# GATv2 layers on one core: the edge sort and the first projection are rearranged

### What is the reference?

```python
h = maximum(layernorm(x), 0)
def gatv2(x, src, dst, Ws, bs, Wd, bd, attn):
    fs = (x @ Ws + bs).reshape(-1, H, D)
    fd = (x @ Wd + bd).reshape(-1, H, D)
    e = leaky_relu(fs[src] + fd[dst], 0.2)
    logits = einsum('ehd,hd->eh', e, attn)
    m = segment_max(logits, dst)
    ex = exp(logits - m[dst])
    alpha = ex / segment_sum(ex, dst)[dst]
    return elu(segment_sum(alpha[:, :, None] * fs[src], dst))
g = layer_norm(gatv2(h, ..., attn1) + h, ln1_w, ln1_b)
out = x + layer_norm(gatv2(g, ..., attno), lno_w, lno_b)
```

### What does the change do?

- Destinations are cast to 16-bit floats, written to memory and broadcast from there, in four parts that all fit beside each other; before, they were broadcast as 32-bit integers into two buffers. The weights are asked for once x has landed.
- The rank comparisons are unrolled, all after the offset tables, with products and subtractions of the projection set between them on VectorE (`weighed`, `below_hi`, `below_mid`). GpSimd has no part in the sort or the projection of layer 0 any more. The bias is added by a one-row matmul.
- Source and destination are packed as (destination + 1) x 1024 + source. The left one-hot is written as f32 already times this value, and one f32 matmul per tile permutes it; `dcol1` and both scaling steps go. The packed values are taken apart by a mask and a shift.
- The permutation matmuls stand between the weight rows k of the blocks F2, F3 and F4.
- A diagonal table of 8 pieces is written by one instruction instead of 8.

The diff, without declarations, with "..." where lines are left out:

```diff
-PT = TU // NB
+VW = 1024
-PART = {("F", 0): 0, ("F", 1): 1, ("F", 2): 2, ("F", 3): 3, ("F", 4): 4}
+BESIDE = [("F", 2), ("F", 3), ("F", 4)]
+STEPS = len(BESIDE) * KC
+def chunk_of(i):
+    return range(i * (TU - UP) // STEPS, (i + 1) * (TU - UP) // STEPS)
...
         @block.sync
-            drow(0)
             for b in range(NB):
                 ...
                 sp.dma_start(h0[0:n, b, :], x[b * P:b * P + n, :]).then_inc(s_x, 16)
-            drow(1)
-            for c in range(2, CHUNK):
-                sp.wait_ge(s_rank, (c - 1) * CTU)
-                drow(c)
+            sp.wait_ge(s_row16, 1)
+            sp.dma_start(dst16.rearrange("(a q p) -> q a p", a=2, p=TE), row16).then_inc(s_dst16, 16)
+            sp.wait_ge(s_dst16, 16)
+            for c in range(CHUNK):
+                sp.dma_start(dst_row[:, c * CE:(c + 1) * CE], row(dst16)[:, c * CE:(c + 1) * CE].partition_broadcast(TE)
+                             ).then_inc(s_drow[c], 16)
...
         @block.gpsimd
-            def permute(c):
-                    ...
-                    pool.tensor_tensor(perm_l[j][2], perm_l[j][0], dcol1[:, bass.ds(t, 1)].to_broadcast([TE, P]),
-                                       ALU.mult).then_inc(s_scaled1, 1)
-            def project(layer):
-                ...
+            def project():     # layer 1 only
+                ...
         @block.scalar
-                    if layer == 0 and i + 1 < len(PROJ) and PROJ[i + 1] in PART:
-                        ...
-                        permute(PART[PROJ[i + 1]])
-            def permute(c):
-                    ...
-                    act.activation(perm_l[j][1], perm_l[j][0], ACT.Copy,
-                                   scale=scol[:, bass.ds(t, 1)]).then_inc(s_scaled0, 1)
             loads = weights(0)
+            act.wait_ge(s_x, NB * 16)
             next(loads)
             small_rows(0)
         @block.vector
+            dve.tensor_copy(row16, raw[:, 0:2, :]).then_inc(s_row16, 1)
...
+            link(dve.tensor_scalar(val[:, :], dcol[:, :], 1.0, float(VW), ALU.add, ALU.mult))
+            dve.tensor_tensor(val[:, :], val[:, :], scol[:, :], ALU.add)
...
+            def ranks(r0, r1):
+                for t in range(r0, r1):
+                    if t % CTU == 0:
+                        dve.wait_ge(s_drow[t // CTU], 16)
+                    if t % 2 == 0 and t >= UE:
+                        dve.wait_ge(s_rank, t - UE + 2)
+                    dve.scalar_tensor_tensor(eqj[:, t % UE, :], dst_row[:, t * TE:(t + 1) * TE], dcol[:, t:t + 1],
+                                             ltmask[0:TE, 0:TE], ALU.is_equal, ALU.mult,
+                                             accum_out=rank[:, t:t + 1]).then_inc(s_rank, 1)
+            def weighed(u):
+                if u == 0:
+                    dve.wait_ge(s_attn, 1)
+                dve.wait_ge(s_pe, PROJ.index(("DF"[u // NB], u % NB)) + 1)
+                if u:
+                    dve.wait_ge(s_fu, u)
+                dve.tensor_tensor(utmp[:, :], ftile[u % 2][:, 0:D], attn_row[:, :], ALU.mult).then_inc(s_um, 1)
+            def below_hi(b):
+                f, o = ftile[b % 2], b * FW
+                dve.wait_ge(s_hi, b + 1)
+                dve.tensor_tensor(f[:, :], f[:, :], FD[0][:, o:o + FW], ALU.subtract).then_inc(s_r1, 1)
+            def below_mid(b):
+                f, o = ftile[b % 2], b * FW
+                dve.wait_ge(s_mid, b + 1)
+                dve.tensor_tensor(FD[2][:, o:o + FW], f[:, :], FD[1][:, o:o + FW], ALU.subtract).then_inc(s_fd, 1)
-            ranks(0)
...
             def set_diag(g):
-                for q in range(QG):
-                    last = dve.tensor_tensor(...)
+                dve.tensor_tensor(...).then_inc(s_diag, 1)     # all QG pieces
-            ranks(1)
+            ranks(0, 20)
+            weighed(0)
             select(0)
             set_diag(2)
             select(1)
             set_diag(3)
-            ranks(2)
+            ranks(20, 40)
+            below_hi(0)
+            weighed(1)
+            ranks(40, 60)
+            below_mid(0)
+            below_hi(1)
+            weighed(2)
             select(2)
             set_diag(4)
             select(3)
-            ranks(3)
+            ranks(60, 80)
...
+            ranks(110, 135)
+            below_mid(3)
+            below_hi(4)
+            ranks(135, TU)
+            below_mid(4)
+            weighed(5)
...
+            for t in range(TU):
+                if t >= UP:
+                    dve.wait_ge(s_permd, t - UP + 1)
+                dve.tensor_scalar(perm_l[t % UP], iota_h[0:TE, 0:P], hif[:, 0, t:t + 1], val[:, t:t + 1],
+                                  ALU.is_equal, ALU.mult)
+                dve.tensor_scalar(perm_r[t % UP], iota_h[0:TE, 0:T], hif[:, 1, t:t + 1], None,
                                   ALU.is_equal).then_inc(s_perm, 1)
+                if t in behind:
+                    weighed(behind[t])
+            weighed(2 * NB - 1)
...
         @block.tensor, project()
                             for c0, c1 in ((0, 512), (512, D)):
                                 last = pe.matmul(o[:, c0:c1], hT[:, k, b * P:(b + 1) * P], ...)
+                            if beside:
+                                beside(BESIDE.index((kind, b)) * KC + k)
+                        if layer == 0:
+                                pe.matmul(o[:, 0:512], ones[0:1, :], bias[v][0:1, 0:512], start=False, stop=True)
+                            last = pe.matmul(o[:, 512:D], ones[0:1, :], bias[v][0:1, 512:D], start=False, stop=True)
...
-                    pe.wait_ge(s_scaled0, t + 1)
-                    pe.wait_ge(s_scaled1, t + 1)
-                    for v in range(2):
-                        last = pe.matmul(ps_perm[:, v * T:(v + 1) * T], perm_l[j][1 + v], perm_r[j], ...)
+            def permute(tiles_of):
+                for t in tiles_of:
+                    pe.wait_ge(s_perm, t + 1)
+                    pe.matmul(ps_perm, perm_l[t % UP], perm_r[t % UP], start=False, stop=False,
+                              skip_group_check=True).then_inc(s_permd, 1)
...
-            project(0, 9)
+            project(0, 9, PROJ.index(BESIDE[0]))
+            pe.wait_ge(s_sel, Q // QG)
+            pe.matmul(ps[:, 512:1024], zeros[:, 0:P], zeros[:, :], start=True, stop=True, skip_group_check=True)
+            project(0, PROJ.index(BESIDE[0]), beside=lambda i: permute(chunk_of(i)))
+            permute(range(TU - UP, TU))
```

### What did one profiled run look like?

How to read it: one execution, slowest core, us unless ns; L and a number is a source line. 1 busy time by engine, 2 the same in 40 slices (tenths; PEclk the granted TensorE clock), 3 DMA queues, 4 the chain that set the end, 5 groups by cost and what they waited for, 6 DMA issues and landing times.

```text
span 1589.8 us, 28549 instructions
## 1 busy us (share of the span) xinstructions
PE 1098.3 (69%) x5253; PEld 616.0 (39%) x5254; DVE 1076.6 (68%) x4222; ACT 634.7 (40%) x1883; POOL 978.1 (62%) x1115
## 2 busy tenths in 40 slices
PE   0465788566666663399999579756766661599982
PEld 0343243333333331266666345433333331355551
DVE  5699888467777777688888742344555554888834
ACT  0322566266666665111111432333444441244433
POOL 0042676288888886288888514488888884255520
PEclk9988667688988897599999789988898996799996
DMA  6310100499999999488888410599999998000001
GB/s 186 123 56 31 60 18 14 162 199 193 208 206 206 209 209 197 143 291 290 290 289 290 127 60 11 116 188 197 209 209 209 209 209 212 4 1 0 0 20 48
DMA packets 70282, 234.38 MB, mean 147 GB/s; under 512 B 9355, under 2 KB 9355, under 8 KB 69342
## 3 DMA queue, kind: packets, MB, share of 16 engines
q0 software_dynamic: 59616, 193.12, 55.2%
q1 hardware_dynamic: 5714, 27.21, 4.6%
q10 hardware_dynamic: 4896, 13.37, 2.7%
HBM read 227.74 MB, written 5.93 MB: 147 GB/s over the span
## 4 chain that ended last, share of the span: by engine, by line
PE 35%; POOL 21%; DVE 13%; DMA 12%; issue 12%; ACT 3%; DVEq 1%; another core or an unknown queue 1%; POOLq 1%; ACTq 0%; SPq 0%
POOL R L489 15%; PE ps L1292 14%; DMA R<-fs_table,edge_ix 9%; PE ps L1227 8%; PE ps L1300 7%; POOL edge_ix L488 5%; DMA R<-in_dst 2%; DVE eqj L819 2%; PE ps L1336 2%; PE ps L1321 2%; DVE R L866 1%; ACT R L612 1%; DVE R L916 1%; DVE h L1100 1%
## 5 line engine op out<-in xcount | busy, mean ns | idle before, releaser
L489 POOL DMA_INDIRECT R<-fs_table,edge_ix x486 | 667.3, 1373 | 113.8 <-issue 72.0
L1255 PE MATMUL ps<-FD,R 128*128 x1944 | 418.0, 372 | 205.0 <-ACT R L612 193.7
L1255 PEld LDWEIGHTS ps<-FD,R 128*128 (+1 forms) x1944 | 209.7, 108 | 413.5 <-issue 342.8
L979 DVE SCALAR_TENSOR_TENSOR R<-R,attn_row 128x768 f32<-128x768 f32 x162 | 155.3, 959 | 172.8 <-DMA R<-fs_table,edge_ix 172.8
L612 ACT ACTIVATE R<-ps 128x776 f32<-128x776 f32 x324 | 250.8, 809 | 25.7 <-PE ps L1255 18.7
L1292 PE MATMUL ps<-R 128*128 128x512 f32 (+2 forms) x972 | 225.2, 395 | 2.3 <-DVE R L1060 2.3
L990 DVE SCALAR_TENSOR_TENSOR R<-R,attn_row 128x96 f32<-128x96 f32 x972 | 186.1, 254 | 0.0
L1292 PEld LDWEIGHTS ps<-R 128*128 128x128 f32 x972 | 146.5, 193 | 81.7 <-issue 81.7
L488 POOL COPY edge_ix<-srcs 128x2 int32 (+1 forms) x243 | 163.4, 672 | 9.0 <-ACT R L612 8.5
L1063 DVE TENSOR_TENSOR R<-R 128x768 f32<-128x768 f32 x162 | 156.3, 965 | 6.1 <-DMA R<-fs_table,edge_ix 5.3
L521 POOL TENSOR_TENSOR R<-R 128x128 bf16<-128x128 bf16 x162 | 82.7, 510 | 101.6 <-DVE R L1068 100.8
(11 more groups left out here) (240 smaller groups left out, 1302.0 us busy)
## 6 DMA issues: line engine op xcount, KB each, us to landing
R<-in_dst SPq DMA_DIRECT2D x4, 2441.4 KB
R<-fs_table,edge_ix POOLq DMA_INDIRECT x486, 7.9
R<-dl_rows SPq DMA_DIRECT2D x3, 1728.0 KB, 10.9
fs_table<-ftile SPq DMA_DIRECT2D x10, 388.0 KB, 2.3
Wm<-in_L_gnn_W1d ACTq DMA_DIRECT2D x6, 384.0 KB, 23.0
Wm<-in_L_gnn_W1s ACTq DMA_DIRECT2D x6, 384.0 KB, 5.3
Wm<-in_L_gnn_Wod ACTq DMA_DIRECT2D x6, 384.0 KB, 6.0
R<-in_L_gnn_Wos ACTq DMA_DIRECT2D x6, 384.0 KB, 6.1
```

The costliest lines, as they stand in the source:

```text
L489: pool.indirect_dma_start(G[j % UN], None, tables[layer], bass.IndirectOffsetOnAxis(ap=edge_ix[:, j:j + 1], axis=0), compute_op=(ALU.add, ...
L979: dve.scalar_tensor_tensor(Y[j % 3], G[j][:, 0:D], 0.0, attn_row[:, :], ALU.max, ALU.mult, accum_out=logits[:, bass.ds(s * H, 1)]).then_in ...
L1255: last = pe.matmul(psz[j % 3][:, c0:c1], onehotT[:, bass.ds(s * P, P)], FD[part][:, bass.ds(b * FW + c0, c1 - c0)], start=part == 0, stop= ...
```

### What were the times without the change?

| | us |
|---|---|
| measured time, median of 3 runs | 1631.96 |
| the 3 runs | 1635.58, 1631.96, 1628.99 |
| span of the profiled execution, first to last instruction | 1589.8 |
| TensorE busy | 1098.3 (69%) |
| VectorE busy | 1076.6 (68%) |
| GpSimd busy | 978.1 (62%) |
| ScalarE busy | 634.7 (40%) |

### Faster or slower?

New time over old: 1.0195, so slower.

The changed kernel took 1670.33 us (median of 4 runs, 1655.25 to 1699.05) against 1633.77 us: 1.0195 times the time before, 95% interval [1.0112, 1.0277]. It is slower, by about 2%; the forecast was 1570 us.

The account below looks back on a forecast made before the run. It took the front's serial permutation chunks and projections as the bound: ranks end near 160 us, permutation near 224, rows out near 234 instead of 296, saving 62 of 1632 us; 1570 us, 8 in 10 between 1545 and 1597.

Parts of the forecast that it names:

- the front: First 296 us, edge sort and layer 0 projection: the only part the change acts on, forecast to save 62 us.
- The rest of the kernel is untouched: Everything after the sorted rows are written out: claimed unchanged, so the 62 us saved carry over to the 1632 us total.
- The attention row lands at 47 us, and the ranks begin near 86: Start of the sort: row at 47 us (44.74 before), rank work about 8 us earlier than the 95.26 us before.
- Ranks, products, subtractions and tables take 74 us: VectorE's rank phase: 43 us of ranks, 15 of products and subtractions, 16 of selects and tables, ending near 160.
- Permutation 62 us, VectorE 0.36 us a tile: After the ranks: 160 x 0.36 us = 58 us plus 4 products on VectorE, TensorE fitting under it, ending near 224.
- The price of the f32 matmul: Way to a slower kernel: permutation matmuls cost TensorE over 0.8 us a tile, 128 us; about 1645 us, slower 0.03.
- Rows out near 234 us: End of the sort: 10 us of unpacking and transposes after 224, sorted rows out near 234 instead of 296.

### Why was the prediction wrong?

The main cause of the measured 2% is a stage that the change does not touch. VectorE's loop over 18 tiles of layer 0's scores is 280 instructions long, counted from the built program with the reading of every sum. After the change it begins a few instructions ahead of a border between fetched blocks, and VectorE stops twice in each turn, about 6 and 4 us, while instructions are loaded: 70.8 us of waits in 7 turns, 49.2 us on the stage (314.4 to 363.6 us), 61 packets of instructions instead of 30. Packets of the instruction queue start in each of the 14 stops of the changed kernel, two in the longer and one in the shorter of a turn; from 395 to 620 us the queue moves nothing in the kernels without the stops (the kernel before, the same with 100 idle instructions, the changed one with 24). With 24 instructions that do nothing set ahead of the loop, the stage takes 313.7 us and the kernel 1627.99 instead of 1665.26 us on the same chip, where the kernel before takes 1627.53. With 196 of them in the kernel before, which has nothing of the change, the same waits appear (70.6 us) and the stage grows to 362.2 us; with 100, it stays at 313.2 us. What decides is the number of VectorE instructions ahead of the loop: it is 1079 in both kernels that stop, and 883, 983 and 1103 in those that do not.

The Trainium skill, page Runtime: NRT & Kernel Launch, section Instruction fetch mechanics, describes this: instructions come in blocks of 256, most engines hold two blocks, and "a taken branch whose target isn't in the current 2-page window forces a DMA fetch". By these figures a loop of 280 fits two blocks for most positions, and needs three where fewer than 24 of its instructions stand ahead of a border (an estimate from that page). The runs agree: in the changed kernel the second stop stands some ten instructions behind the top of the loop. With a border there and the next one 256 further on, the loop that starts behind 1079 instructions has both inside, and those that start behind 883, 983 and 1103 have one each. The block size itself was not measured.

That stage turned the sign, but it is only half of the miss. From the forecast 1570 us to the measured 1670 it is 100 us: 49 are the score stage and 53 the front (together within 2 us of it), where 62 us of gain were forecast and 9.1 reached the first head product. Without the stops the changed kernel takes as long as the kernel before (1.0032 times, interval 0.9992 to 1.0071), and not 62 us less. By its stages it should even be some 9 us faster; where these went is open, and the aggregation of layer 0 (last point) is wide enough to hold them.

Point by point:

- "The rest of the kernel is untouched", about 1290 us, was the step that turned the sign. The source was untouched; the place of its instructions was not. The loss of 49 us there is larger than what the front gained.
- "The attention row lands at 47 us, and the ranks begin near 86": it landed at 67.2 us, and they began at 97.9, 12 us late. The new wait holds the weights, the biases and the row until x has landed, at 22 us; DMA is nearly idle meanwhile (30 GB/s from 10 to 20 us), and then their transfers run beside the broadcast of the destinations, all DMA together moving 130 to 132 GB/s from 40 to 60 us. ScalarE, which evicts the one-hot tables only after that row, and VectorE behind it stood still until then. With the wait taken out (and the 24 idle instructions in) the row landed at 20.6 us, the first head product came 40.4 us earlier, and the kernel took 1585.62 us instead of 1624.96, where the kernel before took 1624.29 on that chip. So this wait was the largest single cost in the front. The forecast asked when the row lands, but no row stood behind its 47 us.
- "Ranks, products, subtractions and tables take 74 us": from 97.9 to 191.6 us, 94 us. The ranks cost what was forecast (33 records in 4.39 us), and with GpSimd idle the longest comparison fell from 1949 to 354 ns. But 19.4 us are waits of VectorE for ScalarE's rounded copies, between the products that it took over. Handing an engine the work of another also hands it the waits of that chain.
- "Permutation 62 us, VectorE 0.36 us a tile": 194.7 to 275.0 us, 80 us, at 0.47 us a tile. The two comparisons now write f32, and start 0.26 and 0.21 us apart, where the 16-bit ones started 0.17 us apart (163.02, 163.19, 163.36 before); the first of them also multiplies now, and no run separates the two. The forecast took its 0.36 us from the 16-bit pair. VectorE sets the pace here (76.9 us busy of 81): its comparisons never wait, while TensorE's permutation matmuls wait for them 4.8 us. TensorE is close behind.
- The price of the f32 matmul, the way named as strongest to a slower kernel, did not come: eight tiles took 2.47 us of TensorE, 0.31 us each, not over 0.8. Its time was also added up wrongly: 128 us of such matmuls and 31 us of projections instead of 62 us are 97 us above 1570, that is 1667 us and not 1645. So that the measured 1670 us is near such a figure is chance.
- "Rows out near 234 us": 281.9. The late start makes up some 12 us of these 48, the rank work 20, the permutation with what stands ahead of it 20; the unpacking was 3 us shorter than forecast. And of the 13.9 us won there, 9.1 remain at the first head product: the sums over segment ends come last now. That work of VectorE began 6.1 us ahead of the rows before (289.73 and 295.83 us), while the last projection was still being evicted, and begins 1.8 us behind them after (283.77 and 281.93 us).
- Aggregation of layer 0, 25 us longer in the profiled run: open. In eight profiles of six kernels it took 225, 225, 250, 255, 260, 266, 270 and 282 us, with no order by kernel: the kernel before had 225, the same with 100 idle instructions 282, with 196 of them 225. All that lies outside the front, the scores and this stage took 727 to 739 us in the eight, so most of what the front and the stops leave of the differences between these profiles comes from here. In the slow stretches GpSimd's issue of a gather takes up to 1.74 us where 0.94 to 0.97 is usual, while VectorE compares and multiplies. It is not evidence on the change; no run was made to find its trigger. The Trainium skill, page SBUF — State Buffer, section SBUF: two separate sides, says that GpSimd and some VectorE operations lock one another out of a shared pair of ports; these durations fit, but no run here shows it alone.

### What carries over to other kernels?

Before blaming data or DMA for a slower stage whose source did not change, look for idle time marked "issue" that returns once a turn, and at the packets of the instruction queue in that stage; a loop as long as this one (280 instructions) can depend on how many instructions stand ahead of it, and a few idle ones (here 24) settle the question in one run. It should help to keep such loop bodies short enough for any position, here for instance with fewer than 18 tiles a turn; no run tried that. A wait that puts one transfer first should hold back only what is not needed early: here one row behind it kept TensorE, VectorE and ScalarE idle until 67 us. And where whole runs spread by more than the effect, compare the durations of stages, and check whether the profiled execution is a typical one: that of the kernel before was some 40 us shorter than its median.

### What did the runs show that was not expected?

- A refill inside a loop costs VectorE about 10 us a turn (5.6 + 4.0), though the instruction queue's share of the DMA time is 0.1% over the span and 0.3% in that stage; it moved 0.50 MB of 230.
- 70.8 us of stops became 49.2 us of stage, because gathers run ahead during a stop: VectorE's waits for them in this stage fell from 89.7 to 68.3 us.
- One stage, with the same instructions and data, took 225 to 282 us.
